# Rope partner by a shuffle on VectorE in place of partner projections, and the first loads of k and q between stores

## What was changed

The partner columns of q and k are no longer projected: the weights have six blocks of 128 columns in place of eight, and a chunk six projection blocks, which take turns in four PSUM banks across chunks. VectorE multiplies the rotary block by a sin table whose partitions are shuffled once at the start, and by cos, and shuffles the sin product across partitions (`stream_shuffle`, within each 32 partitions). Seven matmuls ahead of the first product are gone. The loads of k and q of the first group, which stood before the stores of the third chunk (k, first half of q) and of the fourth (second half of q), stand between the stores of the third and behind those of the fifth; those of the second group move behind the stores of the sixth, seventh and eighth chunks. The rows of a stack are interleaved (a term's rows are three partitions apart). The weights come in pieces of one block each.

```diff
-    WARM = 7
+    BLOCKS = 6
+    TURN = [8 * (d // 8) + (d + HALF // 2) % HALF for d in range(32)]
...
-        p1_bank = [bank[b % 4] for b in range(8)]
+        def p1_bank(s, b):
+            return bank[(BLOCKS * s + b) % 4]
...
+        def w_blocks(n):
+
+            first, stride = (0, 6, 3)[n], (2, 1, 2)[n]
+            return [(w_raw[:, :, w_piece[n].start + P * b:w_piece[n].start + P * (b + 1)],
+                     w_qkv.rearrange("(k p) n -> p k n", p=P)[:, :, (first + stride * b) * P:(first + stride * b + 1) * P])
+                    for b in range(2)]
...
-                        at = half * ROWS + n * HD
-                        sp.dma_start(k_stack[p][at:at + HD, :, :].bitcast(fp32), k_rows[half, :, TERMS_K[n], :, :])\
+                        rows = slice(half * ROWS + n, half * ROWS + STACK, NT)
+                        sp.dma_start(k_stack[p][rows, :, :].bitcast(fp32), k_rows[half, :, TERMS_K[n], :, :])\
...
-            phase1(0, False)
-            phase1(1, False, 0)
-            phase1(BATCH - 2, False, 1)
-            phase1(BATCH - 1, True)
+            def store_parts(n, sides=(1, 0, 3, 2)):
+                i, s = divmod(n, 2)
+                for a in sides:
+                    dst = (q_parts if a < 2 else k_parts)
+                    rows = dst[ds(i * C, C), :, s * CH:(s + 1) * CH]\
+                        .rearrange("(m j) part t -> j m part t", j=2)[a % 2]
+
+                    sp.wait_ge(lo_done[a], START + n + 1)
+                    sp.dma_start(rows, parts[:, a, :, :].bitcast(fp32)).then_inc(parts_stored[a], 16)
+
+            def chunk(n):
+                if n < CHUNKS - 2:
+
+                    sp.wait_ge(x_lo_done, n + 1)
+                    load_x(n + 2, n % 2)
+                if n == CHUNKS - 1:
+                    load_shift(0, 0)
+                store_parts(n)
+
+            def batch_stored(b):
+                for a in range(4):
+                    sp.wait_ge(parts_stored[a], START + PARTS_STORE * QC * (b + 1))
+
+            chunk(0)
+            chunk(1)
+            sp.wait_ge(x_lo_done, 3)
+            load_x(4, 0)
+            store_parts(2, (1,))
+            batch_stored(0)
+            load_k(0, 0)
+            store_parts(2, (0,))
+            load_q(0, 0, 0)
+            store_parts(2, (3, 2))
+            chunk(3)
+            chunk(4)
+            load_q(0, 0, 1)
+            chunk(5)
+            load_k(1, 1)
+            chunk(6)
+            load_q(1, 1, 0)
+            chunk(7)
+            load_q(1, 1, 1)
...
-                pe.wait_ge(k_ones[0], 1)
-                for m in range(WARM):
-                    nc.tensor.matmul(bank[4], k_stack[0][:, 0, 0:P], k_stack[0][:, 0, 0:CH], start=True, stop=True)
...
-            chunk(4, 0, range(8), 0, (2, 4, 6))
-            chunk(5, 1, range(8), 6, (2, 4, 6))
-            chunk(6, 0, range(8), 12, (0, 2, 4, 6))
-            chunk(7, 1, range(8), 20, (2, 4))
+            chunk(4, 0, range(BLOCKS), 0, (1, 3, 4))
+            chunk(5, 1, range(BLOCKS), 6, (1, 3, 4))
+            chunk(6, 0, range(BLOCKS), 12, (0, 1, 3, 4))
+            chunk(7, 1, range(BLOCKS), 20, (1, 3))
...
+            nc.vector.stream_shuffle(sin_turned[:, :], sin_sb[:, :], TURN).then_inc(sin_done, 1)
+            dve.wait_ge(sin_done, 1)
...
             def rope(n, s, side):
-                b, cols = 4 * side, slice(s * CH, (s + 1) * CH)
-                dve.wait_ge(proj_done, 8 * n + b + 2)
-
+                b, cols = 3 * side, slice(s * CH, (s + 1) * CH)
+                dve.wait_ge(proj_done, BLOCKS * n + b + 1)
+                nc.vector.tensor_tensor(rope_t[:, side, :], p1_bank(s, b), sin_turned[:, cols], ALU.mult)\
+                  .then_inc(rope_sin_done[side], 1)
                 dve.wait_ge(rope_added[side], START + n)
-                nc.vector.tensor_tensor(rope_a[:, side, :], p1_bank[b], cos_sb[:, cols], ALU.mult)\
-                  .then_inc(proj_read[b], 1)
-                nc.vector.tensor_tensor(rope_r[:, side, :], p1_bank[b + 1], sin_sb[:, cols], ALU.mult)\
-                  .then_inc(proj_read[b + 1], 1)
+                nc.vector.tensor_tensor(rope_a[:, side, :], p1_bank(s, b), cos_sb[:, cols], ALU.mult)\
+                  .then_inc(rope_cos_done[side], 1)
+                dve.wait_ge(rope_sin_done[side], START + n + 1)
+                nc.vector.stream_shuffle(rope_r[:, side, :], rope_t[:, side, :], TURN)\
+                  .then_inc(rope_turned[side], 1)
...
+            pool.wait_ge(w_hi0_done, 1)
             nc.gpsimd.memset(k_stack[1][:, :, :].bitcast(fp32), 1.0).then_inc(k_ones[1], 1)
```

More of the change, by code:

```diff
@@ L113, in build_attention_ffn_block @@
         with ExitStack() as raw:
-            w_raw = sb_in(raw, "w_raw", [P, KC, 8 * P], fp32)
+            w_raw = sb_in(raw, "w_raw", [P, KC, 6 * P], fp32)
             x_raw = sb_in(raw, "x_raw", [P, 2, KC, CH], fp32)
@@ L124, in build_attention_ffn_block @@
         with ExitStack() as p1:
-            w_hi = sb_in(p1, "w_hi", [P, KC, 8 * P], fp32r)
-            w_lo = sb_in(p1, "w_lo", [P, KC, 8 * P], fp32r)
+            w_hi = sb_in(p1, "w_hi", [P, KC, 6 * P], fp32r)
+            w_lo = sb_in(p1, "w_lo", [P, KC, 6 * P], fp32r)
             cos_sb = sb_in(p1, "cos_sb", [P, T], fp32)
             sin_sb = sb_in(p1, "sin_sb", [P, T], fp32)
+            sin_turned = sb_in(p1, "sin_turned", [P, T], fp32)
             x_hi = [sb_in(p1, f"x_hi{s}", [P, KC, CH], fp32r) for s in range(2)]
@@ L131, in build_attention_ffn_block @@
             rope_a = sb_in(p1, "rope_a", [P, 2, CH], fp32)
+            rope_t = sb_in(p1, "rope_t", [P, 2, CH], fp32)
             rope_r = sb_in(p1, "rope_r", [P, 2, CH], fp32)
@@ L198, in build_attention_ffn_block @@
         proj_done = sem("proj_done")
-        proj_read = [sem(f"proj_read{b}") for b in range(8)]
-        rope_terms = [sem(f"rope_terms{s}") for s in range(2)]
+        rope_cos_done = [sem(f"rope_cos_done{k}") for k in range(2)]
+        rope_sin_done = [sem(f"rope_sin_done{k}") for k in range(2)]
+        rope_turned = [sem(f"rope_turned{k}") for k in range(2)]
+        v_copied = [sem(f"v_copied{v}") for v in range(2)]
+        sin_done = sem("sin_done")
         rope_added = [sem(f"rope_added{s}") for s in range(2)]
@@ L205, in build_attention_ffn_block @@
         lo_done = [sem(f"lo_done{a}") for a in range(4)]
-        proj_read[2], proj_read[6] = lo_done[1], lo_done[3]
-        v_copied = [proj_read[3], proj_read[7]]
+        proj_read = [rope_cos_done[0], lo_done[1], v_copied[0], rope_cos_done[1], lo_done[3], v_copied[1]]
         parts_stored = [sem(f"parts_stored{a}") for a in range(4)]
@@ L248, in build_attention_ffn_block @@
         START = 2
-        from_start = [*proj_read[:2], *proj_read[4:6], *v_copied, *lo_done, *rope_added, *parts_stored,
+        from_start = [*rope_cos_done, *rope_sin_done, *rope_turned, *v_copied, *lo_done, *rope_added, *parts_stored,
                       score_full, pv_done, pv_free, *o_stored, *silu_done,
@@ L271, in load_w @@
             def load_w(n):
-                sp.dma_start(w_raw[:, :, w_piece[n]], w_qkv.rearrange("(k p) n -> p k n", p=P)[:, :, w_piece[n]])\
-                  .then_inc(w_loaded[n], 16)
+                for dst, src in w_blocks(n):
+                    sp.dma_start(dst, src).then_inc(w_loaded[n], 16)
             load_x(0, 0)
@@ L306, in load_q @@
                     for half in range(HALVES):
-                        at = half * ROWS + n * HD
-                        sp.dma_start(q_stack[p][at:at + HD, qc, :, :].bitcast(fp32), q_rows[half, :, TERMS_Q[n], :, :])\
+                        rows = slice(half * ROWS + n, half * ROWS + STACK, NT)
+                        sp.dma_start(q_stack[p][rows, qc, :, :].bitcast(fp32), q_rows[half, :, TERMS_Q[n], :, :])\
                           .then_inc(q_loaded[p][qc], 16)
@@ L318, in load_shift @@
                                  mx_rows[half * MPC:(half + 1) * MPC, :]).then_inc(shift_loaded, 16)
[L320 to L345, removed]
@@ L533, in first_scores @@
                 if n < RING:
-                    pe.wait_ge(proj_read[4 + n], START + CHUNKS)
+                    pe.wait_ge(proj_read[2 + n], START + CHUNKS)
                 scores(0, n)
             def projection(n, s, b):
-                if b in (3, 4):
-                    pe.wait_ge(w_lo_done, (0, 3, 4).index(b) + 1)
+                if b in (2, 3):
+                    pe.wait_ge(w_lo_done, b)
                 if b < 4:
-                    pe.wait_ge(proj_read[b + 4], START + n)
+                    pe.wait_ge(proj_read[b + 2], START + n)
                 else:
@@ L547, in projection @@
                 passes = [(w, x, k) for w, x in w_x for k in range(KC)]
-                if b % 4 < 3:
-                    cols = slice((3 * (b // 4) + b % 4) * P, (3 * (b // 4) + b % 4 + 1) * P)
+                side, kind = divmod(b, 3)
+                if kind < 2:
+                    cols = slice((2 * side + kind) * P, (2 * side + kind + 1) * P)
```

(55 more changed lines are left out.)

4 lines of the change are left out of this document (2 added, 2 removed).

## The program it belongs to

```python
# x: (4, 1024, 256), 16 heads of 16, rotary part: the first 8 of each head
q, k, v = (proj(wq), proj(wk), proj(wv))              # x @ w.T, split into heads
q1, q2 = q[..., :8], q[..., 8:]                        # k the same way
q1r = q1 * cos + rotate_half(q1) * sin                 # rotate_half: [-x[4:8], x[0:4]]
q = concatenate([q1r, q2])
att = softmax(einsum('bhqd,bhkd->bhqk', q, k) / 4)
x = layernorm(x + (att @ v) @ wo.T)
# FFN on int8 weights, 256 -> 1024 -> 256, scales per column
x = layernorm(x + down(silu(gate(x)) * up(x)))
```

## Baseline

| | before |
|---|---|
| median of three runs | 1019.89 us (1019.18 to 1035.2) |
| profiled execution, its own time | 1029.12 us |
| its span | 1027.3 us |
| TensorE busy | 984.4 us (96%) |
| VectorE busy | 817.9 us (80%) |
| ScalarE busy | 677.7 us (66%) |
| GpSimd busy | 216.4 us (21%) |

### Its profile

The page is one execution under the profiler, slowest core; times in us unless marked ns, Lnnn a source line. Parts: engine busy times, 40 slices in busy tenths (PEclk is TensorE's granted clock), DMA queues, the critical chain, the costliest instruction groups (busy, mean ns, idle before and its releaser), DMA issues.

```text
span 1027.3 us, 19887 instructions
## 1 busy us (share of the span) xinstructions
PE 984.4 (96%) x5895; PEld 528.1 (51%) x5895; DVE 817.9 (80%) x1023; ACT 677.7 (66%) x1273; POOL 216.4 (21%) x166
## 2 busy tenths in 40 slices
PE   8999999999999999999999999999999999999995
PEld 6877533333333333333333333333342688888884
DVE  4368899999999999999999999999942466666665
ACT  3332677777777777777777777777776445545542
POOL 4754400000000000000000000000001456666643
PEclk9999999999999999999999999999996899999999
DMA  7894213403133032230331304313202222222001
GB/s 268 235 315 172 84 30 51 69 21 53 40 55 52 22 53 48 43 55 22 52 56 38 52 22 67 52 27 61 76 7 67 70 65 83 82 82 75 28 21 42
DMA packets 47730, 72.16 MB, mean 70 GB/s; under 512 B 9808, under 2 KB 21712, under 8 KB 47696
## 3 DMA queue, kind: packets, MB, share of 16 engines
q1 hardware_dynamic: 43184, 67.15, 28.0%
q10 hardware_dynamic: 4512, 4.59, 1.3%
HBM read 45.49 MB, written 25.69 MB: 69 GB/s over the span
## 4 chain that ended last, share of the span: by engine, by line
PE 74%; ACT 13%; DVE 5%; issue 4%; DMA 2%; POOL 1%; SPq 0%; DVEq 0%; POOLq 0%; ACTq 0%
PE ps L613 25%; PE ps L527 24%; ACT probs L824 12%; PE ps L711 8%; PE ps L751 5%; PE ps L553 4%; PE ps L635 2%; PE ps L482 2%; PE ps L560 2%; DMA q_parts<-parts 1%; DVE mx L991 1%; PE ps L643 1%; DVE fused L1168 1%; PE ps L491 1%; DVE x L1127 1%
## 5 line engine op out<-in xcount | busy, mean ns | idle before, releaser
L991 DVE TENSOR_REDUCE mx<-ps 128x1 f32<-128x1024 f32 x512 | 602.3, 1217 | 43.0 <-PE ps L482 42.9
L824 ACT ACTIVATE probs<-ps 128x512 f32<-128x512 f32 x1024 | 529.2, 603 | 155.8 <-PE ps L527 155.8
L482 PE MATMUL ps<-k_stack,q_stack 48*128 48x512 f32 x1024 | 396.4, 467 | 2.2 <-DVE mx L991 2.1
L527 PE MATMUL ps<-q_stack,k_stack 50*128 50x512 f32 x1024 | 377.8, 450 | 19.9 <-ACT probs L824 3.5
L527 PEld LDWEIGHTS ps<-q_stack,k_stack 50*128 50x128 f32 x1024 | 168.9, 185 | 308.7 <-ACT probs L824 278.1
L613 PE MATMUL ps<-probs,v_ones 128*32 128x512 f32 x2048 | 277.1, 613 | 0.7 <-ACT probs L824 0.7
L482 PEld LDWEIGHTS ps<-k_stack,q_stack 48*128 48x128 f32 x1024 | 164.9, 184 | 31.5 <-DVE mx L991 14.1
L1264 POOL COPY v_ones<-v_all 128x512 f32 (+1 forms) x16 | 9.8, 614 | 572.1 <-PE ps L613 572.1
L1168 DVE SCALAR_TENSOR_TENSOR fused<-ps,su_sb,silu 128x512 f32<-128x512 f32 x64 | 47.3, 747 | 69.6 <-ACT silu L901 52.1
L1353 POOL TENSOR_TENSOR f_lo<-fused,f_hi 128x512 fp32r<-128x512 f32 x64 | 84.4, 1320 | 61.8 <-ACT f_hi L906 60.8
L906 ACT ACTIVATE f_hi<-fused 128x512 fp32r<-128x512 f32 x64 | 40.4, 631 | 67.1 <-DVE fused L1168 67.1
(11 more groups left out here) (96 smaller groups left out, 797.7 us busy)
## 6 DMA issues: line engine op xcount, KB each, us to landing
k_stack<-k_parts SPq DMA_DIRECT2D x96, 128.0 KB, 4.5
q_stack<-q_parts SPq DMA_DIRECT2D x192, 64.0 KB, 4.7
q_parts<-parts SPq DMA_DIRECT2D x16, 512.0 KB, 3.6
k_parts<-parts SPq DMA_DIRECT2D x16, 512.0 KB, 3.1
x_raw<-x_cols SPq DMA_DIRECT2D x8, 512.0 KB, 5.7
y_raw<-o_sb SPq DMA_DIRECT2D x128, 32.0 KB
y_in<-y_raw SPq DMA_DIRECT2D x16, 256.0 KB
r_in<-row_rinv SPq DMA_DIRECT2D x16, 256.0 KB
```

Of the source, the lines that this page charges most:

```text
L482: ins = nc.tensor.matmul(mscore[r % 2][:, half * NB:(half + 1) * NB], q_stack[p][at, qc, h, qt * P:(qt + 1) * P], k_stack[p][at, h, half * ...
L527: nc.tensor.matmul(score_bank(n), k_stack[p][at, h, kt * P:(kt + 1) * P], q_stack[p][at, qc, h, :], start=True, stop=True).then_inc(score_ ...
L824: nc.scalar.activation(probs[:, rt % 2, h, :], score_bank(G * rt + h), ACT.Exp, scale=SCALE)\
L991: nc.vector.tensor_reduce(out=mx[:, (r // MPC) % 2, at:at + 1], in_=mscore[r % 2], axis=AX.X, op=ALU.max).then_inc(mscore_free[r % 2], 1)
```

## Expected

TensorE was taken to bound the projection stage, with GpSimd, DMA queues and VectorE close behind; gains of 5 to 6 us in the first four chunks and 3 us in the last four took 1019.9 to 1012 us, range 1004 to 1019.

## Timing with the edit

Slower: a run takes 0.53% more time than it did.

The changed kernel took 1023.37 us (median of 11 runs, 1020.97 to 1030.22); the kernel before took 1019.45 us in the same rounds. The ratio is 1.0053, with a 95% interval of 1.003 to 1.0075: it is slower by half a per cent, where 8 us less were forecast. The ratio is one of means, and leaves out the single slow execution of before (1035.2 us).

A forecast was written before the change was run, and what follows sets the result against it.

The forecast's parts named there:

- the sum: Whole kernel: 5 to 6 us from the first four chunks plus 3 us from the last four, 8 us off 1019.9.
- The rest of the kernel isn't touched, so only the first 110 us can pay: Scores and FFN, behind the projection stage: unchanged, so any gain must come from the first 110 us.
- The gain of the projection stage, 8 us: Projection stage, eight chunks: 21.6 us of TensorE removed, but only 8 us expected back because other engines are close behind.
- 5 to 6 us in the first four chunks: First four projection chunks: 42 us become 36 to 37, held by GpSimd's 29.95 us and DMA queues 35 us full.
- 3 us in the last four: Last four projection chunks: 53 us become 50 with VectorE as limit and hand-overs left; TensorE alone would give 11.
- 35 us of 42: First four projection chunks: DMA queues 0.84 full, counted among what keeps TensorE's saving from all coming back.
- VectorE as the limit of the last four chunks: Last four projection chunks: VectorE's 42.56 us busy plus eight shuffles makes 48 us of 53.
- The shuffle was put at 0.68 us: VectorE in the last four projection chunks: each of eight shuffles estimated at one more product of 0.68 us.

## Afterwards

### Why the prediction was wrong

The forecast was 1012 us, 8 us less; measured was 1023.4 us, 4 us more.

- **The main cause is TensorE's clock at the end of the attention, a term the sum didn't have.** There the maxima are done and TensorE has less to do. In the traced execution of the changed kernel the clock stood at half from about 767 to 797 us, and a step took 4.07 us instead of 2.65. With extra, unused matmuls in those steps the changed kernel took 1015.7 instead of 1023.4 us, 7.7 us less, and the two don't overlap: at most 1018.8 us with them in ten executions, at least 1021.0 us without in 11. (Where the clock fell is seen in the one traced execution; for the other ten there is only their mean clock, 0.973 to 0.984, and this gap.) The same matmuls left the kernel before at its median (1020.1 us), since more than half of its executions don't lose the clock there anyway: they take 1017 to 1020 us at 0.995 to 0.997, the others mostly 1026 us and more at 0.986 and less.
- **"The rest of the kernel isn't touched, so only the first 110 us can pay"** is the step that failed. What TensorE, VectorE and ScalarE do behind the projection stage is the same (only the loads into the stacks go to interleaved rows, which alone on the kernel before changed neither time nor clock), but it begins 8.5 us earlier, and the clock behaved otherwise. The Trainium skill, page "TensorE: Matmul & The Clock Gate", section "Part 1: The HAM clock gate (the "warmup" mystery)", says that the gate judges TensorE's activity in windows that run freely and aren't restarted with the kernel, so that the moment of a transition differs between runs. That one and the same kernel has two kinds of executions here fits with it, but no run shows that this is the reason; that all 11 executions of the changed kernel were long isn't explained by it.
- **The warning stood in the page before.** Its profiled execution took 1029.1 us where the median was 1019.9 us, and its row of granted clocks has a dent at slices 31 and 32 of 40. Measured against that trace the change did gain: 8.5 us at the start of the attention. Measured against the executions that make the median (9 of the 11 of before took 1018 to 1020 us, and elsewhere such executions had a mean clock of 0.995 or more, which leaves no room for such a dent), the changed kernel adds one. In this row every digit is the mean granted clock of 26 us, first of before, then of after:

```profile
PEclk9999999999999999999999999999996899999999
```

```profile
PEclk9989999999999999999999999999995899999999
```

- **The gain of the projection stage, 8 us, was right by accident in the traced pair and too high elsewhere.** The attention starts at 114.3 us instead of 122.8 us in those two. The forecast made this up of 5 to 6 us in the first four chunks, held back by GpSimd and the DMA queues, and 3 us in the last four. The traces have all of TensorE's saving in the first part (the first score products of the fifth chunk start at 46.1 us instead of 58.1) and a loss of 3.5 us from there to the attention. With the clock held at the end in both kernels the change is worth 4.4 us (1015.7 against 1020.1 us). The third digit of the second row is the other loss: ScalarE waits for stores to land and for a late load of x in queues that are 0.94 full, VectorE waits for ScalarE, TensorE waits 3.0 us for a maximum, and its clock is at half from 54 to 60 us. On top of the unused matmuls, a second buffer for the stored parts alone gave 1015.6 us, earlier loads of x alone 1015.6 us, and both 1007.5 us (four executions), with a clock of 1.00 in the whole stage and the attention starting at 109.6 us. The forecast had taken the DMA queues as a sum of time (35 us of 42) to be fitted under TensorE's, and not as latency in the order of an engine that others follow. The same page of the Trainium skill, section "HAM oscillation — how this bites in real kernels", describes a kernel whose TensorE loses its clock while it waits for a DMA; here the wait comes through two other engines, and the trace agrees: 1.00 before it, 0.50 behind it.
- **VectorE as the limit of the last four chunks** was right in kind: 42.6 of 46 us busy behind the stall. But with both waits cured TensorE waited for VectorE's maxima for only 4.6 us between 20 and 115 us. The shuffle was put at 0.68 us; the trace has 0.744 us in the median of 16. The page "VectorE: DVE Perf Modes" of the Trainium skill, section "The perf-mode tier table", gives a shuffle of four times the columns about 2400 ns; a quarter of that is an estimate of 600 ns for this one, and the measured 744 ns decides.
- **That the shuffles, the interleaved rows or the moved loads bring the fall** was tested and isn't so. With each rotary block but the first projected twice, so that TensorE has its work back and all else of the change stays, the clock held in 7 of 10 executions (but the time was 1024.8 us, as the rest of the change then only costs). With the interleaved rows alone on the kernel before it held in 4 of 10, much as in the unchanged kernel (3 of 10 and 13 of 25 in other rounds).

What stays open is why a stage that ends 8 us sooner turns a fall in some of the executions into one in all. How often the kernel before falls differs between rounds (a mean clock of 0.986 or less in 10 of 25, 10 of 25, 8 of 19 and none of 7 executions), and the changed kernel was run without the extra matmuls in one set of rounds only. That an earlier fall in the projection stage decides it isn't so: with earlier loads of x alone and no extra matmuls, the clock still fell in the projection stage, and 4 of 10 executions then took only 1013.6 to 1016.4 us. The kernel with both cures was not run without the extra matmuls, and the cures were not put on the kernel before.

### What to carry to other kernels

Compare the profiled execution's own time and clock with the median before anything is summed: if they differ, the trace shows one kind of execution and the median another. Where TensorE's work thins out, as in the last steps of this attention, look at its granted clock: here a change 650 us upstream went with a fall there in the traced execution, and with a long time in all 11. A few unused matmuls in that stretch tested for it and cured it. When work is taken off the busiest engine of a stage whose DMA queues are nearly full, follow each in-order engine that waits for a transfer: taking away one of two such waits gave nothing here, and curing both gave 8 us.

### What the runs showed that was not expected

- One and the same program has two kinds of executions 9 us apart (1018.7 to 1020.2 us, and 1027.5 us and more), by whether the granted clock stays at 0.997 or falls to about 0.985 in the mean; no instruction of it differs.
- More matmuls took less time: in the traces, from 760 to 800 us the changed kernel ran 144 of them at a mean clock of about 0.6, with the extra ones 244 at 1.00, and its attention ended 5.5 us sooner by the start of the last exponential (786.7 against 792.2 us).
- The mean clock in single executions separates causes that the time alone mixes: the unchanged kernel had a median of 1027.5 us in ten executions and of 1019.6 us in the 25 beside them.
